# A field-by-field copy of the turned embeddings for the DNN's first layer

### What is the reference?

```python
e = emb_table[ids]                      # (2048, 24, 128) float32
att = e
for l in range(3):
    Q, K, V = (heads(att @ W[l]) for W in (Wq, Wk, Wv))   # 2 heads of 64
    probs = softmax(einsum('bhfd,bhgd->bhfg', Q, K), axis=-1)
    att = einsum('bhfg,bhgd->bhfd', probs, V).reshape(B, F, E) + att
att_out = att.reshape(B, F * E) @ final_w
h = relu(e.reshape(B, F * E) @ W1 + b1)  # W1: (3072, 32), the first layer
h = relu(h @ W2 + b2)
return sigmoid(att_out + sigmoid(h @ W3 + b3))
```

### What does the change do?

GpSimd gets a helper `fields`, which copies a set of `eT` into `e_fields`, laid out field x sample, after it has issued the gathers of the same set of the next iteration. The DNN's matmuls read `e_fields[:, f, :]` (64 samples side by side) where they read `eT[:, :, :, f]` (64 samples, 32 places apart). They wait for the four copies of their iteration; ScalarE's overwriting of a set of `eT` waits for GpSimd's copy of it where it waited for the DNN. The DNN's slots become 3 to 5 (5 to 7 in iteration 0), and the copy of the sum is in slot 8.

```diff
--- before.py
+++ after.py
@@ -64,10 +64,10 @@
     NG = B * F // P
     FULL = JOBS - NS
     PREP = FULL
-    DNN0 = 1
-    DNN0_FIRST = 4
+    DNN0 = 3
+    DNN0_FIRST = 5
     DNN_SLOTS = 3
-    DNN_COPY = 7
+    DNN_COPY = 8
     FM = F // QB
     CH = 512
     DONE_QUADS = LAST * ITB // QB
@@ -122,6 +122,7 @@
         rows = sb("rows", [P, NS * GPS, E])
         eT = sb("eT", [P, NS, SB, Q])
         attT = sb("attT", [P, NS, SB, Q])
+        e_fields = sb("e_fields", [P, F, ITB])
         high = sb("high", [P, 2, ROWS], f32r)
         low = sb("low", [P, 2, ROWS], f32r)
         keys = sb("keys", [P, H, SB, F])
@@ -176,6 +177,8 @@
         gathered = [sem(f"gathered{s}") for s in range(NS)]
         rows_turned = sem("rows_turned")
         rows_free = sem("rows_free")
+        fields_done = sem("fields_done")
+        fields_free = sem("fields_free")
         e_copied = sem("e_copied")
         keys_done = sem("keys_done")
         keys_copied = sem("keys_copied")
@@ -263,7 +266,16 @@
 
         @block.gpsimd
         def _(pool):
-            def gather_iteration(i, first):
+            def fields(n, s, first=False):
+
+                pool.wait_ge(e_copied, n * NS + s + 2)
+                if not first:
+                    pool.wait_ge(dnn_done, n)
+                pool.sem_inc(fields_free, 1)
+                nc.gpsimd.tensor_copy(e_fields[:, :, s * SB:(s + 1) * SB],
+                                      eT[:, s, :, 0:F].rearrange("p b f -> p f b")).then_inc(fields_done, 1)
+
+            def gather_iteration(i, first, fields_first=False):
 
                 if not first:
                     pool.wait_ge(gathered[NS - 1], 16 * GPS * i)
@@ -279,6 +291,8 @@
                             out=rows[:, s * GPS + k, :], out_offset=None, in_=emb_table,
                             in_offset=bass.IndirectOffsetOnAxis(ap=ids_now[:, s * GPS + k:s * GPS + k + 1], axis=0),
                         ).then_inc(gathered[s], 16)
+                    if not first:
+                        fields(i - 1, s, fields_first)
 
             nc.gpsimd.memset(blocks[:], 0.0).then_inc(zeroed, 1)
             nc.gpsimd.memset(ones[:], 1.0).then_inc(zeroed, 1)
@@ -287,8 +301,11 @@
             pool.wait_ge(ids_ready, 1)
             gather_iteration(0, True)
             pool.wait_ge(ids_ready, NG // P)
-            with pool.Fori(1, NI) as i:
+            gather_iteration(1, False, True)
+            with pool.Fori(2, NI) as i:
                 gather_iteration(i, False)
+            for s in range(NS):
+                fields(LAST, s)
 
 
         @block.tensor
@@ -369,7 +386,7 @@
                 if dnn0 <= c < dnn0 + DNN_SLOTS:
 
                     if c == dnn0:
-                        pe.wait_ge(e_copied, (i + 1) * NS + 1)
+                        pe.wait_ge(fields_done, (i + 1) * NS)
                     if c == dnn0 and not first:
                         pe.wait_ge(dnn_copied, i)
                     step = FM // DNN_SLOTS
@@ -378,7 +395,7 @@
                             f = m * QB + q
                             last = nc.tensor.matmul(
                                 dnn_ps[q * Q:(q + 1) * Q, 0:ITB], w1_sb[:, f, :],
-                                eT[:, :, :, f], start=(m == 0), stop=(m == FM - 1))
+                                e_fields[:, f, :], start=(m == 0), stop=(m == FM - 1))
                     if c == dnn0 + DNN_SLOTS - 1:
                         last.then_inc(dnn_done, 1)
 
@@ -488,7 +505,7 @@
 
                 act.wait_ge(rows_turned, i * NS + s + 1)
                 if not first:
-                    act.wait_ge(dnn_done, i)
+                    act.wait_ge(fields_done, (i - 1) * NS + s + 1)
                     act.wait_ge(att_done, full_jobs(i - 1, s))
                 nc.scalar.copy(eT[:, s, :, 0:F],
                                turn_ps[:, 0:ROWS].rearrange("p (b f) -> p b f", b=SB)).then_inc(e_copied, 1)
```

### What did one profiled run look like?

How to read it: one execution, slowest core, us unless ns; L and a number is a source line. 1 busy time by engine, 2 the same in 40 slices (tenths; PEclk the granted TensorE clock), 3 DMA queues, 4 the chain that set the end, 5 groups by cost and what they waited for, 6 DMA issues and landing times.

```text
span 1318.9 us, 63693 instructions
## 1 busy us (share of the span) xinstructions
PE 1305.3 (99%) x24799; PEld 1120.1 (85%) x24799; DVE 1146.6 (87%) x3353; ACT 1171.5 (89%) x3122; POOL 396.3 (30%) x424
## 2 busy tenths in 40 slices
PE   7999999999999999999999999999999999999998
PEld 5888888888888888888888888888888888888886
DVE  4888888898888888888988888888889888888888
ACT  5899889998899998899988999988999889999887
POOL 6422333223333123332133332233321333322300
PEclk9999999999999999999999999999999999999999
DMA  3100000000000000000000000000000000000000
GB/s 80 33 15 16 24 24 24 14 12 22 24 24 19 13 16 24 24 24 14 12 22 24 24 20 12 16 24 24 24 14 12 22 24 24 20 12 16 24 2 3
DMA packets 18103, 26.94 MB, mean 20 GB/s; under 512 B 10240, under 2 KB 11928, under 8 KB 18076
## 3 DMA queue, kind: packets, MB, share of 16 engines
q0 software_dynamic: 12288, 25.19, 7.3%
q1 hardware_dynamic: 5788, 1.37, 0.5%
HBM read 26.53 MB, written 0.01 MB: 20 GB/s over the span
## 4 chain that ended last, share of the span: by engine, by line
PE 98%; DVE 1%; DMA 0%; SPq 0%; issue 0%; ACT 0%; ACTq 0%
PE keys_ps L344 36%; PE values_ps L357 17%; PE out_ps L317 16%; PE scores_ps L331 14%; PE dnn_ps L379 6%; PE turn_ps L303 5%; PE values_ps L364 4%; DMA b_sb<-in_L_rec_b_dram 0%; PE scores_ps L404 0%; PE out_ps L404 0%; PE dnn_ps L422 0%; PE dnn_ps L454 0%; PE turn_ps L447 0%; PE keys_ps L404 0%; DVE logit L826 0%
## 5 line engine op out<-in xcount | busy, mean ns | idle before, releaser
L278 POOL DMA_INDIRECT rows<-in_L_rec_emb_table_dram,ids_now x384 | 387.6, 1009 | 782.8 <-PE turn_ps L303 675.1
L537 ACT COPY blocks<-probsT 32x192 f32<-32x192 f32 x1024 | 357.7, 349 | 46.0 <-DVE probsT L682 37.1
L344 PE MATMUL keys_ps<-high,mT_high 128*128 128x384 f32 x768 | 299.6, 390 | 0.6 <-DVE low L655 0.6
L344 PE MATMUL keys_ps<-high,mT_low 128*128 128x384 f32 x768 | 259.1, 337 | 0.0
L344 PE MATMUL keys_ps<-low,mT_high 128*128 128x384 f32 x768 | 258.9, 337 | 0.0
L317 PE MATMUL out_ps<-blocks,values 128*64 128x96 f32 x4096 | 225.5, 252 | 0.0
L317 PEld LDWEIGHTS out_ps<-blocks,values 128*64 128x64 f32 x4096 | 177.4, 136 | 47.2 <-issue 30.9
L563 ACT COPY keys<-keys_ps 128x384 f32<-128x384 f32 x384 | 181.6, 473 | 12.7 <-PE keys_ps L344 2.4
L568 ACT COPY keys<-keys_ps 128x384 f32<-128x384 f32 x384 | 184.6, 481 | 4.2 <-PE keys_ps L344 0.5
L547 ACT ACTIVATE probs<-centred 128x192 f32<-128x192 f32 x384 | 140.1, 365 | 34.9 <-DVE centred L718 18.4
L517 ACT COPY values<-values_ps 128x512 f32<-128x512 f32 x256 | 153.3, 599 | 14.9 <-PE values_ps L357 14.8
(11 more groups left out here) (110 smaller groups left out, 1839.8 us busy)
## 6 DMA issues: line engine op xcount, KB each, us to landing
rows<-in_L_rec_emb_table_dram,ids_now POOLq DMA_INDIRECT x384
w_sb<-in_L_rec_W_dram SPq DMA_DIRECT2D x1, 384.0 KB
x_int<-in_r_x_dram SPq DMA_DIRECT2D x1, 192.0 KB, 2.7
wq_sb<-in_L_rec_Wq_dram SPq DMA_DIRECT2D x1, 192.0 KB
wk_sb<-in_L_rec_Wk_dram SPq DMA_DIRECT2D x1, 192.0 KB
wv_sb<-in_L_rec_Wv_dram SPq DMA_DIRECT2D x1, 192.0 KB
cst<-consts_dram SPq DMA_DIRECT2D x1, 145.5 KB, 2.5
b_sb<-in_L_rec_b_dram SPq DMA_DIRECT2D x8, 0.1 KB
```

Source lines behind the costliest of these rows:

```text
L278: nc.gpsimd.indirect_dma_start(out=rows[:, s * GPS + k, :], out_offset=None, in_=emb_table, in_offset=bass.IndirectOffsetOnAxis(ap=ids_now ...
L344: last = nc.tensor.matmul(keys_ps[:, h, 0:ROWS], m_part[:, lay, h, :], in_part[:, c % 2, :], start=(n == 0), stop=(n == len(passes) - 1))
L537: last = nc.scalar.copy(blocks[p, b % 3, :, q, :], probsT[p, b % 2, :, 0:F])
```

### How fast was the old version?

| | before |
|---|---|
| time, median of 3 | 1320.56 us |
| span of the profiled execution | 1318.9 us |
| TensorE busy | 1305.3 us, 99% |
| VectorE busy | 1146.6 us, 87% |
| ScalarE busy | 1171.5 us, 89% |
| GpSimd busy | 396.3 us, 30% |
| TensorE on the chain of waits that ended last | 98% of the span |
| of it the DNN's first layer (L379) | 6% of the span |
| GpSimd's memset of 128 x 2304 float32 | 2.0 us |
| GpSimd waiting for TensorE to turn rows | 675.1 us in 34 waits |
| granted TensorE clock | full in every slice |

### Did it help?

Slower: a run takes 5.3% more time than it did.

The changed kernel took 1391.09 us, median of 4 runs (1390.38 to 1391.81), against 1320.66 us before: 5.3% slower, ratio 1.0534 with a 95% interval of 1.0519 to 1.0549. The forecast was 1281 us.

A forecast was written before the change was run, and what follows sets the result against it. The prediction took TensorE, 98% of the chain of waits, to bound the kernel where the change acts: 1320.6 us, minus 46 for packed reads, plus 6 for waits, gives 1281 us, range 1267 to 1299.

The forecast's parts named there:

- may slow VectorE a little: GpSimd's four copies an iteration, done before slot 3, might slow VectorE slightly; no size given; GpSimd is 30% busy.
- by its memset's rate: Each of GpSimd's four copies an iteration was put at some 0.5 to 1 us from its memset's rate.
- The forecast's slower case: GpSimd's strided copies hold VectorE or come late; softmax or slot 3 stalls 2 us an iteration: 1338 us; chance of slower 0.06.
- Its other half: In the case of 1338 us, GpSimd's copies come late, so that slot 3 stalls; 2 us an iteration for either half.
- all of the 46 us: Packed reads save 0.48 us a DNN step on TensorE, 3 steps in each of 32 iterations: 46 us before waits.
- 0.31 forecast: A DNN step of 16 matmuls on TensorE falls from 0.79 to 0.31 us with packed reads.
- The interpolation between 48 and 96 packed columns: From 15 ns at 48 and 29 ns at 96 columns, a packed 64-column DNN record costs about 20 ns.
- nearly all of it would arrive: Of TensorE's 46 us saving, all but 3 to 10 us shortens the kernel; the sum takes off 6.
- 3 to 10 us for waits: TensorE's waits at slot 3 and ScalarE's lack of room in slots 3 to 5: 0.1 to 0.3 us an iteration.
- ScalarE's period of 3.46 us: Mid-iteration, ScalarE's exponentials follow each other by 3.46 us against TensorE's 3.42 us, so ScalarE is full too.
- TensorE's arrival: With the DNN out of slots 1 and 2, TensorE reaches slot 3 about 1.6 us earlier and may wait shortly for blocks.

### Why was the prediction wrong?

**The main cause of the slowdown: GpSimd's copies hold VectorE, and this costs 76 us.** A GpSimd copy that reads SBUF and a VectorE instruction that reads two operands from SBUF did not run side by side. `mark_part`, a product of 8 elements a partition, rose from 158 to 626 ns on average and to 1476 ns at most; both of its stretched instances in the iteration looked at end within 0.05 us of the end of a copy. Over the whole trace, all 96 VectorE instructions with two SBUF inputs that overlap a copy are stretched, and none with one input in PSUM or a single one is. With the copies replaced by memsets of the same length, in the same places and with the same signals (the matmuls then read a constant), the kernel took 1315.4 us in place of 1391.1, and no `mark_part` was longer than 171 ns. With the copies added to the kernel before and read by nobody, it took 1384.0 us in place of 1320.7. This agrees with the Trainium skill, "SBUF — State Buffer", section "Who interferes with whom", which says that a VectorE instruction with two SBUF inputs contends with a GpSimd instruction that reads SBUF, and not with one that only writes it; the memsets are this case's number for the second half. They also write packed places where the copies write runs of 16, and no run separates this from the reading.

The stretch costs time though VectorE is only 89% busy, because it falls where the next iteration's softmax begins: the maximum, the exponential and, behind it in ScalarE's program order, the copy of the keys move back together, and TensorE stood idle for 1.16 us ahead of its scores behind one such stretch.

**The step of the forecast that failed** is this one: it said that the copies "may slow VectorE a little" and put the term at nothing in its sum, since GpSimd was 30% busy. It also put a copy at 0.5 to 1 us "by its memset's rate", which gives 0.33 us (384 against 2304 elements in 2.0 us); a copy took 0.88. The measured price of the hold is 76 / 32 = 2.4 us an iteration. That the copying engine was 30% busy said nothing on what it takes from its neighbour. The forecast's slower case did name the hold, at 2 us an iteration and 1338 us. It was still 53 us short: 12 us on the hold, 23 us on the moved slots, and 18 us because it let all of the 46 us arrive. Its other half, copies that come late, did not happen: the DNN's matmuls waited for them once, for 1.1 us.

**That the matmuls would be faster on packed columns was right, in kind and nearly in size.** A step of the DNN fell from 0.80 to 0.36 us (0.31 forecast), 0.44 us in 96 steps (3 in each of 32 iterations), 42 us of TensorE's time against 46 forecast. The interpolation between 48 and 96 packed columns was good to 3 ns a record. The Trainium skill, "SBUF — State Buffer", section "Door 1: The DMA port swizzle", says that accesses which leave a 16-byte line each time pay for it; the step here was 128 bytes, and the direction agrees, though no run here varies the step.

**That nearly all of it would arrive was wrong, quite apart from the copies.** The forecast took off 3 to 10 us for waits. With packed reads in the old slots and no copies, the kernel took 1304.1 us: 16.6 of the 42 us arrived. The forecast had read ScalarE's period of 3.46 us from the middle of an iteration, where TensorE needs 3.42 us, and looked at no other place. In slots 1 to 5 of the 12 of an iteration, where the work passes from ScalarE to VectorE and back, the exponentials of that run are 3.70, 3.36, 3.83 and 3.45 us apart. TensorE's three slots with short steps are each 0.42 us shorter, but the slot behind them is 0.65 us longer (4.07 us against 3.42): TensorE waits there for ScalarE's keys and VectorE's `low`. The DNN's long steps stood just there and hid it: TensorE was on 98% of the chain before, and on 64% with short steps. A share of 98% says that an engine sets the time now, not how far it can be shortened.

**The move of the slots was mis-sized.** The change also moved the DNN's steps from slots 1 to 3 to slots 3 to 5. The forecast gave all waits together, the one in slot 3 included, up to 0.3 us an iteration. The move alone, with strided reads and no copies, cost 22.7 us (1343.4 against 1320.7 us), 0.7 us an iteration: 0.58 us of waits ahead of slot 3, and 0.13 us because a step put the next slot back by 0.66 us in slot 1 and by 0.79 us in slot 5. The forecast compared TensorE's arrival only with the blocks' copy; ScalarE copies the next keys after the blocks and the exponential, so that the scores wait as well. In the iteration looked at, the stretch ahead of slot 3 lost two steps and became only 0.96 us shorter.

**The terms side by side.** Before 1320.7; the slots, +22.7 to 1343.4; packed reads and GpSimd's memsets and signals in place of copies, -28.0 to 1315.4; the real copies, +75.7 to 1391.1 us. The terms depend on the order: packed reads bring 16.6 us in the old slots and 28.0 us behind the move. The traces show why. From the keys of slot 1 to those of slot 5 an iteration takes 15.13 us before and 15.06 us with the slots moved; with packed reads it takes 14.52 us in the old slots and 14.48 us in the new ones with memsets, nearly the same wherever the short steps stand. Old slots have all three steps in this stretch, and 0.6 us is all that was gained there. The move put the third step behind it, into slot 5, where it adds to the iteration in full: packed reads bring 0.42 us more there (4.21 to 3.79 us), and the step still costs 0.33 us over the kernel with the old slots, 11 us in 32 iterations, about the difference between 1304.1 and 1315.4 us.

### What carries over to other kernels?

Before giving an "idle" GpSimd a copy, list what VectorE runs beside it: if these are operations with both inputs in SBUF, count each copy's duration, and up to some 0.6 us ahead of it, as VectorE's time, and ask where in its chain it falls. When the engine that bounds a kernel is to be shortened, look at the other engines' periods in every slot, the ones beside the shortened work above all, and follow each in-order queue one instruction further than the wait that you have in mind. Matmuls that read every 32nd float32 column cost here 2.2 times as much as packed ones (0.80 against 0.36 us for 16 records of 64 columns), but packing pays only as far as nobody else is near the bound.

### What was not expected of the hardware?

The hold begins earlier than the copy's record. One `mark_part` starts at 668.98 us and ends at 670.44; the copy is recorded from 669.54 to 670.40. It is usually 0.16 us long, so it would have ended 0.4 us ahead of the copy's recorded start, yet it was held. Held instructions began up to 0.61 us ahead of the copy's record; of those that began later than that, only one, 0.51 us ahead, was not held. GpSimd's gather before it (recorded until 669.55) is no explanation by itself: in the kernel before, gathers run at the same places, and no `mark_part` was longer than 171 ns. What GpSimd takes ahead of a copy's record was not measured; the profile says that its spans are rough.

A held instruction seems to wait as a whole. It ends after the copy's record by a time that grows with its size: 0.04 us for 8 elements a partition (57 `mark_part`), 0.23 us for 192, 0.41 to 0.43 us for 384 (`low`). This is about 1 ns an element, as between VectorE's usual 354 ns for 192 elements and 549 ns for 384. So the longest `low` took 1907 ns, 1359 more than the usual 548, for a copy of at most 947 ns: it began 0.61 us ahead of the copy's record and ended 0.43 us after it.

The hold goes the other way too. GpSimd's own copy of 12 identifiers grew from 193 to 311 ns on average in the changed kernel, and was 191 ns again with memsets. In the timelines of after, VectorE's and GpSimd's, it meets `low`:

```profile
671.02 0.55 DVE L672 TENSOR_TENSOR low<-eT,high 128x384 fp32r<-128x384 f32 x1
```

```profile
671.26 0.36 POOL L282 COPY ids_now<-ids 128x12 int32 x1 [0.86 <-DMA rows<-in_L_rec_emb_table_dram,ids_now]
```

In 28 of 32 cases it starts while a `low` runs, which keeps its usual time, and ends 0.05 us after the end of that `low`; before the change it nearly always met a reduction, and took 0.19 us.
